# A mixture-of-experts kernel: routed outputs added into a scratch array by accumulating indirect DMAs, with 21 early tiles

## The chip, the cores and the metric

The kernel runs on one core of a Trainium2 chip. Its engines run side by side, each with its own queue: TensorE (PE, with its weight loads as PEld), VectorE (DVE), ScalarE (ACT), GpSimd (POOL) and SyncE (SP), which here only starts DMAs. The metric is the device time of one execution in microseconds (us), the median over runs.

## What is computed

`x` holds 4096 tokens of 512 features (16 sequences of 256). Each goes through a linear layer with a low-rank addition chosen by sequence, then through a shared feed-forward block and the two best of eight experts:

```python
h      = x @ W.T + scal[a] * (x @ A[a].T) @ B[a].T                  # a = adapter of the sequence
shared = (silu(h @ Ws_gate) * (h @ Ws_up)) @ Ws_down                # hidden 704
scores = softmax(h @ W_router); two best experts per token
routed = sum over the two: score * (silu(h @ We_gate[e]) * (h @ We_up[e])) @ We_down[e]    # hidden 352
out    = x + routed + shared
```

## The kernel before, in words

All products are made in halves: each float32 operand is split into a high and a low float16 part, and three of the four products are summed. A tile is 128 tokens; there are T = 32. The shared block is cut into two halves of 352, so that it has the shape of two experts. Weights come as 30 chunks (three kinds for ten "experts", `chunk(q)`); each is loaded in float32 to a landing place (`landing(q)`), summed by ScalarE (`sum_w`), scaled (`scale_w`) and split into high and low parts by ScalarE (`split_w`, L681) and VectorE (`low_w`, L857).

The work runs in four stages.

1. Conditioning: 32 steps, one tile each. `h` is made and written to DRAM in rows (`h_dram`) and transposed (`ht_dram`). 22 chunks (Q1) are prepared beside it, two in three steps.
2. Early shared slots: a slot is one tile through one expert-shaped block: gate and up products (L1294, L1301), their product on VectorE (L1123), a split, a transposition (L1326), the down product (L1346). S1T = 13 early tiles make 26 slots. Beside them VectorE works out the routing, the last 8 chunks are prepared, and GpSimd scatters 4096 x 2 records into `meta_dram` (L546), which gives for each of ET = 71 routed tiles its tokens. The shared result of each early tile, with `x` added, is stored to `part_dram`.
3. Routed slots: 71, one per tile of tokens gathered for one expert. GpSimd copies the index column (L563) and gathers rows of `h_dram` by an indirect DMA (L566); TensorE transposes them (L1182), and ScalarE writes the scaled result to `yout` (L776), which SP stores to `y_dram` (L453).
4. Late shared slots: the other 19 tiles, 38 slots. Beside them GpSimd combines: for each of all 32 tiles it gathers two rows per token from `y_dram` (L590), adds the two (L597), adds the shared result (L600) and stores the tile to the output (L606). One early and one late tile alternate. VectorE adds the down product to `acc` (L1146); SP reloads `acc` with rows of `x` (`load_acc`, L443) once the output store from the same buffer has landed.

`Slot` numbers the slots c = 0 to 134 in this order: N1 is the first routed one, N2 the first late one. In each engine's slot c the down product belongs to slot c - 1. `yout`, `acc`, `ht` and the gather's landing `hin` have two buffers each, so they tie the engines together; all waits are on semaphores named after their event (`s_y`: a routed output written, `s_wfree`: a chunk done, `s_pst`: a partial stored).

## Time and profile before

| | |
|---|---|
| median of three runs | 1107.12 us (1105.16 to 1107.23) |
| the profiled execution | 1113.0 us, of which 1111.5 us are the span from its first to its last instruction |
| TensorE busy | 1027.6 us (92%), weight loads 626.6 us |
| VectorE, ScalarE, GpSimd busy | 571.5, 544.7, 352.0 us |
| mean granted TensorE clock | 0.979 of full |
| DMA | 135.41 MB, 121 GB/s of DRAM traffic over the span |

Read it by stages: a share of busy time over the whole span hides that the four stages have different limits. In the views below a row of the timeline is: start, duration, engine, line, operation, output and input with shapes, count, and in brackets the idle time of the engine just before and what ended it.

### The profile page before, as it was taken

To read this page: it belongs to the slowest core of one execution; us is meant where nothing else is said; L and a number is where in the kernel's file an instruction comes from. 1 tells how busy PE (TensorE), PEld (TensorE's weight loads), DVE (VectorE), ACT (ScalarE), POOL (GpSimd) and SP (SyncE) were. 2 spreads that over 40 slices of the span, in tenths; PEclk is the share of its full clock that TensorE was granted. 3 is DMA by queue.
4 is the path that set the end of the run, shared out by engine and by line. 5 is a ranking of instruction groups with operands and counts; after the bars stand their busy time and mean duration, and the time that the engine had idled before them with its cause. 6 is when DMAs were issued, how large, how long until landed. Compare 5 with 4: busy or idle time off the path is not lost.

```text
span 1111.5 us, 23166 instructions
## 1 busy us (share of the span) xinstructions
PE 1027.6 (92%) x7475; PEld 626.6 (56%) x7476; DVE 571.5 (51%) x1445; ACT 544.7 (49%) x747; POOL 352.0 (32%) x486
## 2 busy tenths in 40 slices
PE   4999999998999699999999999999999988788796
PEld 3566665555555466666666666666665544444453
DVE  6888897586555533333333333333335544444554
ACT  4788788434344355555555555555553322222232
POOL 1000010006773211211112112111105777777743
PEclk9999999999999899999999999999999999999899
DMA  5666776413343122222222222222224444554441
GB/s 162 204 236 229 251 232 225 137 58 111 96 102 77 51 93 75 85 85 75 91 79 79 90 75 86 84 75 93 77 95 133 149 144 141 160 156 147 149 123 57
DMA packets 71939, 135.41 MB, mean 122 GB/s; under 512 B 14504, under 2 KB 24888, under 8 KB 71896
## 3 DMA queue, kind: packets, MB, share of 16 engines
q1 hardware_dynamic: 55320, 87.47, 24.4%
q0 software_dynamic: 16576, 47.36, 14.7%
q8 instruction: 28, 0.46, 0.2%
...
HBM read 87.33 MB, written 47.46 MB: 121 GB/s over the span
## 4 chain that ended last, share of the span: by engine, by line
PE 54%; DVE 14%; POOL 11%; DMA 8%; issue 7%; ACT 4%; SPq 1%; POOLq 1%; DVEq 0%; ACTq 0%
PE ps L1294 19%; PE ps L1346 16%; PE ps L1301 10%; PE ps L1182 3%; DMA wu<-in_x_dram 3%; PE ps L1326 3%; POOL route L590 3%; POOL route L597 3%; PE ps L1175 2%; POOL stage L600 1%; POOL acc L600 1%; DMA out_dram<-stage 1%; DVE wg L829 1%; DVE wg L857 1%; DVE small L788 1%
## 5 line engine op out<-in xcount | busy, mean ns | idle before, releaser
L1294 PE MATMUL ps<-wg,ht 128*128 (+1 forms) x1080 | 326.2, 314 | 0.0
L1294 PE MATMUL ps<-wu,ht 128*128 (+1 forms) x1080 | 325.7, 314 | 0.0
L1346 PE MATMUL ps<-wd,at 128*128 128x512 f16 (+3 forms) x1215 | 294.3, 388 | 3.2 <-ACT at L759 3.1
L1123 DVE SCALAR_TENSOR_TENSOR act<-ps,cu,act 128x352 f32<-128x352 f32 x135 | 78.6, 582 | 363.9 <-ACT act L766 363.8
L770 ACT ACTIVATE a<-act,fsm 128x352 f16<-128x352 f32 x135 | 79.4, 588 | 275.9 <-DVE fsm L804 275.9
L1346 PEld LDWEIGHTS ps<-wd,at 128*128 128x128 f16 (+1 forms) x1215 | 119.6, 100 | 139.7 <-issue 19.8
L759 ACT ACTIVATE at<-ps 128x768 f16<-128x768 f16 x135 | 109.3, 809 | 146.0 <-PE ps L1326 146.0
L1301 PE MATMUL ps<-wu,ht 128*128 (+1 forms) x540 | 166.1, 318 | 0.0
L1301 PE MATMUL ps<-wg,ht 128*128 (+1 forms) x540 | 165.6, 317 | 0.0
L1294 PEld LDWEIGHTS ps<-wg,ht 128*128 128x128 f16 x1080 | 105.9, 98 | 57.2 <-issue 0.3
L1294 PEld LDWEIGHTS ps<-wu,ht 128*128 128x128 f16 x1080 | 106.1, 98 | 56.8 <-issue 0.3
L563 POOL COPY idx<-meta 128x1 int32 (+1 forms) x71 | 13.6, 191 | 323.6 <-PE ps L1182 305.9
L766 ACT ACTIVATE act<-ps,cg 128x352 f32<-128x352 f32 x135 | 74.7, 553 | 64.9 <-PE ps L1301 62.8
L1326 PE MATMUL ps<-ident,a 128*128 128x128 f16 (+1 forms) x810 | 68.2, 221 | 36.7 <-DVE a L1135 36.6
L1135 DVE SCALAR_TENSOR_TENSOR a<-act,fsm,a 128x352 f16<-128x352 f32 x135 | 81.2, 601 | 40.0 <-ACT a L770 40.0
L1175 PE MATMUL ps<-cw,xt 128*128 128x512 f16 x384 | 88.6, 381 | 4.1 <-DVE h L835 4.1
L1326 PEld LDWEIGHTS ps<-ident,a 128*128 128x128 f16 (+1 forms) x810 | 58.4, 107 | 56.8 <-DVE a L1135 45.5
L566 POOL DMA_INDIRECT stage<-h_dram,idx x71 | 69.4, 978 | 53.5 <-POOL idx L563 53.5
L546 POOL DMA_INDIRECT meta_dram<-route,pos x64 | 66.5, 1039 | 62.8 <-DVE pos L1063 43.6
L1146 DVE SCALAR_TENSOR_TENSOR acc<-ps,cy,acc 128x512 f32<-128x512 f32 x64 | 47.7, 746 | 62.5 <-DMA acc<-in_x_dram 58.5
L686 ACT ACTIVATE ht<-ps 128x1024 f16<-128x1024 f16 x71 | 71.8, 1012 | 8.1 <-PE ps L1182 8.1
L590 POOL DMA_INDIRECT route<-y_dram,posb x64 | 63.0, 984 | 35.8 <-POOL posb L586 25.1
...
## 6 DMA issues: line engine op xcount, KB each, us to landing
y_dram<-route SPq DMA_DIRECT2D x71, 256.0 KB, 2.0
wu<-in_x_dram SPq DMA_DIRECT2D x32, 256.0 KB, 4.4
h_dram<-h SPq DMA_DIRECT2D x32, 256.0 KB, 2.5
ht_dram<-hturn SPq DMA_DIRECT2D x32, 256.0 KB, 2.8
ht<-ht_dram SPq DMA_DIRECT2D x32, 256.0 KB, 3.1
acc<-in_x_dram SPq DMA_DIRECT2D x32, 256.0 KB, 3.0
out_dram<-acc POOLq DMA_DIRECT2D x18, 256.0 KB, 2.4
part_dram<-acc SPq DMA_DIRECT2D x13, 256.0 KB, 2.1
```

Source lines behind the costliest of these rows:

```text
L590: pool.indirect_dma_start(out=gathered[k], out_offset=None, in_=y_dram, in_offset=bass.IndirectOffsetOnAxis(ap=posb[:, cols + k:cols + k + ...
L686: nc.scalar.activation(ht[:, s.hpar, :, :, :], p_fth, ACT.Copy).then_inc(s_fht, 1)
L759: nc.scalar.activation(at[:, prev.par, :, :, :], p_at, ACT.Copy).then_inc(s_at, 1)
L766: nc.scalar.activation(act[:, :], p_g[s.par], ACT.Silu, scale=col(cg, s.n)).then_inc(s_silu, 1)
L770: nc.scalar.activation(a16[:, HI, :], act[:, :], ACT.Copy, scale=fsm[:, 2:3]).then_inc(s_ahi, 1)
L1123: V.scalar_tensor_tensor(out=act[:, :], in0=p_u[s.par], scalar=col(cu, s.n), in1=act[:, :], op0=ALU.mult, op1=ALU.mult).then_inc(s_a, 1)
L1135: V.scalar_tensor_tensor(out=a16[:, LO, :], in0=act[:, :], scalar=fsm[:, 2:3], in1=a16[:, HI, :], op0=ALU.mult, op1=ALU.subtract).then_inc ...
L1175: mm = pe.matmul(dst, lhs(k, a_), rhs(k, b_), start=(m == 0), stop=(stop and m == len(parts) - 1))
L1294: pe.matmul(dst[s.par], ht[:, s.hpar, HI, k, :], weights(w, s, e, k, wh), start=(k == 0 and wh == HI), stop=False)
L1301: mm = pe.matmul(dst[s.par], ht[:, s.hpar, LO, k, :], weights(w, s, e, k, HI), start=False, stop=(k == KD - 1))
L1326: mm = pe.transpose(p_at[0:m, a_, k, :], a16[:, a_, k * P:k * P + m], ident16[:, :])
L1346: mm = pe.matmul(p_y[prev.par], at[0:rows, prev.par, a_, k, :], weights(wd, prev, e, k, b_)[0:rows], start=(m == 0), stop=(m == len(parts) ...
```

## The change

- `S1T` goes from 13 to 21 tiles: 42 early slots, 71 routed ones, 22 late ones. The number of slots stays 135.
- `y_dram` and `part_dram` give way to `sum_dram`, float32 rows of all tokens and 128 spare rows. The shared results of early tiles are stored in it; for late tiles GpSimd's queue copies rows of `x` into it by 12 DMAs from DRAM to DRAM at the end of the conditioning stage.
- Each routed tile's output is added to the rows of its tokens by one indirect DMA with an addition (`add_y`), issued from GpSimd. Each waits until the previous one has landed, since a token's two rows lie in two tiles. Empty places of a routed tile go to the spare rows. ScalarE's write to `yout` waits for `s_add` in place of `s_yst`.
- GpSimd's combine stage is gone. Early tiles go from `sum_dram` to the output by 21 DMAs on its queue; late tiles are loaded from `sum_dram` into `acc` in place of `x` by SP, the shared products are added and SP stores them. The first late tile is computed without a start value, and its sums are added on VectorE afterwards. All of this waits for the last addition.
- Chunks: 18 in the conditioning stage (three in five steps), 12 in early slots 8, 10, ..., 26, 30 and 34. There are four landing places in place of two, and loads are issued two slots ahead. The gathers' wait for the last chunk is replaced by one for the tiles' experts (`s_et`); `hin` moves to `route`; the first pieces of `meta_dram` are written from `ht`.

```diff
...
-    S1T = 13
+    S1T = 21
...
-    y_dram = nc.dram_tensor("y_dram", [ET * P, D], F32).ap()
-    part_dram = nc.dram_tensor("part_dram", [S1T * P, D], F32).ap()
+    sum_dram = nc.dram_tensor("sum_dram", [TOKENS + P, D], F32).ap()
...
+        by_kind = [w[:, E - 1, :, :, :].rearrange("p k a d -> p (k a d)").bitcast(F32) for w in (wg, wu, wd)]
...
-        hin = stage[:, 0:2 * D].bitcast(F16).rearrange("p (b a d) -> p b a d", b=2, a=2)
-        part = stage[:, 2 * D:3 * D]
+        first_sum = stage[:, 2 * D:3 * D]
...
+        hin = route[:, 4 * D:6 * D].bitcast(F16).rearrange("p (b a d) -> p b a d", b=2, a=2)
         yout = route[:, 0:2 * D].rearrange("p (b d) -> p b d", b=2)
-        gat = route[:, 2 * D:6 * D].rearrange("p (b s d) -> p b s d", b=2, s=2)
...
         QN = 3 * EX
-        Q1 = 22
-        FIRST = 7
+        Q1 = 18
...
-        sum_step = {q: 3 * (q // 2) - 1 + q % 2 for q in range(Q1)}
-        sum_slot = {q: FIRST + 4 * ((q - Q1) // 2) + q % 2 for q in range(Q1, QN)}
-        sum_slot[QN - 1] += 2
...
+        sum_step = {q: 5 * q // 3 for q in range(Q1)}
+        sum_slot = {q: FIRST + 2 * (q - Q1) for q in range(Q1, QN)}
+        sum_slot[QN - 2] += 2
+        sum_slot[QN - 1] += 4
...
-            for start, end, per, lead in ((N1, N2, 2, 3), (N2, NS, 4, 3)):
+            for start, end, per, lead in ((N1, N2, 2, 3), (N2, NS, 4, 5)):
...
         def landing(q):
-            return stage_late if q % 2 == 0 and q != QN - 1 else stage
+            if q < Q1:
+                return stage_late if q % 2 else stage
+            if q < QN - 3:
+                return by_kind[q % 3]
+            return stage_late if q == QN - 2 else stage
+
+        def same_place(q):
+
+            before = [p for p in range(q) if landing(p) is landing(q) or (landing(p) is stage_late and q % 3 == DOWN and
+                                                                          Q1 <= q < QN - 3)
+                      or (q == QN - 2 and Q1 <= p < QN - 3 and p % 3 == DOWN)]
+            return max(before, default=-1) + 1
...
-                if q >= 2:
-                    sp.wait_ge(s_wfree, q - 1)
+                if q < Q1:
+                    if q >= 2:
+                        sp.wait_ge(s_wfree, q - 1)
+                elif same_place(q):
+                    sp.wait_ge(s_wfree, same_place(q))
...
                 store_ht(t)
-                if t == T - 3:
-                    load_w(Q1 + 1)
...
-            def store_part(s):
+                sp.dma_start(acc[:, s.tpar, :], rows(x_rows, s.tile)).then_inc(s_xin[s.tpar], 16)
+
+            def store_sum(s):
                 sp.wait_ge(s_acc, s.k + 1)
-                dst = part_tiles[s.tile] if isinstance(s.tile, int) else part_tiles[ds(s.tile, 1)].rearrange("a p d -> (a p) d")
-                sp.dma_start(dst, acc[:, s.tpar, :]).then_inc(s_pst[s.tpar], 16)
...
-            def store_y(s):
-                sp.wait_ge(s_y, s.j + 1)
-                dst = y_tiles[s.j] if isinstance(s.j, int) else y_tiles[ds(s.j, 1)].rearrange("a p d -> (a p) d")
-                sp.dma_start(dst, yout[:, s.par, :]).then_inc(s_yst[s.par], 16)
+                sp.dma_start(rows(sum_tiles, s.tile), acc[:, s.tpar, :]).then_inc(s_pst[s.tpar], 16)
...
+            def load_sum(k):
+
+                b = (S1T + k) % 2
+                if k < 2:
+                    sp.wait_ge(s_pst[b], 16 * ((S1T + 1 - b) // 2))
+                else:
+                    sp.wait_ge(s_out[b], 16 * (k // 2))
+                sp.dma_start(acc[:, b, :], sum_tiles[S1T + k]).then_inc(s_xin[b], 16)
+
+            def store_out(k):
+
+                b = (S1T + k) % 2
+                if k == 0:
+                    sp.wait_ge(s_accx, 1)
+                else:
+                    sp.wait_ge(s_acc, 2 * (S1T + k + 1))
+                sp.dma_start(out_rows[S1T + k], acc[:, b, :]).then_inc(s_out[b], 16)
+
+            def load_due(c):
+                for q in range(Q1, QN):
+                    if c == (sum_slot[q] - 2 if q >= Q1 + 3 else 3 + q - Q1):
+                        if q == Q1:
+                            sp.wait_ge(s_hlo, T)
+                            sp.wait_ge(s_rd, 1)
+                        load_w(q)
...
             sp.wait_ge(s_h, T)
             for t in range(2):
                 load_acc(Slot(2 * t))
             for t in range(S1T):
...
+                load_due(2 * t)
+                store_sum(Slot(2 * t + 1))
                 if t + 2 < S1T:
                     load_acc(Slot(2 * t + 4))
-
-            with sp.Fori(0, (ET - 3) // 2) as i:
-                for c in range(N1, N1 + 2):
-                    store_y(Slot(c, i))
+                load_due(2 * t + 1)
...
             load_ht(Slot(N2))
...
             load_ht(Slot(N2 + 2))
...
+
+            sp.wait_ge(s_add, 16 * ET)
+            sp.dma_start(first_sum[:, :], sum_tiles[S1T]).then_inc(s_xr, 16)
+            load_sum(1)
+            for k in range(T - S1T):
+                if k + 2 < T - S1T:
+                    load_ht(Slot(N2 + 2 * k + 4))
+                store_out(k)
+                if k + 2 < T - S1T:
+                    load_sum(k + 2)
+            for b in range(2):
+                sp.wait_ge(s_out[b], 16 * ((T + 1 - b) // 2 - (S1T + 1 - b) // 2))
...
-            zeros = x16[:, :, :, :].rearrange("p b a d -> p (b a d)").bitcast(F32)[:, 0:SLOTS * 4 // P]
-            pool.memset(zeros, 0.0).then_inc(s_z, 1)
-            pool.wait_ge(s_z, 2)
-            pool.dma_start(meta_dram.rearrange("(p j) c -> p (j c)", p=P), zeros).then_inc(s_meta0, 16)
+            pool.memset(empty, 0.0).then_inc(s_z, 1)
+            pool.iota(places.bitcast(I32), [[1, SLOTS // P]], base=0, channel_multiplier=SLOTS // P).then_inc(s_z, 1)
...
+            pool.wait_ge(s_pad0, 1)
+            pool.dma_start(meta_dram.rearrange("(p j) c -> p (j c)", p=P), empty).then_inc(s_meta0, 16)
...
+            for t in range(S1T, T + 1):
+                pool.dma_start(sum_tiles[t], x_rows[t % T]).then_inc(s_sum0, 16)
             pool.wait_ge(s_rt, T)
...
-            pool.wait_ge(s_wfree, QN)
+            pool.wait_ge(s_et, 1)
...
-                col = meta[:, s.j, 0:1] if isinstance(s.j, int) else \
-                    meta[:, ds(s.j, 1), 0:1].rearrange("p a c -> p (a c)")
+                col = meta[:, s.j, 3:4] if isinstance(s.j, int) else \
+                    meta[:, ds(s.j, 1), 3:4].rearrange("p a c -> p (a c)")
                 pool.tensor_copy(idx[:, s.hpar:s.hpar + 1], col.bitcast(I32)).then_inc(s_ix, 1)
...
+            def add_y(s):
+
+                pool.wait_ge(s_y, s.j + 1)
+                if s.c > N1:
+                    pool.wait_ge(s_add, s.j * 16)
+                pool.nop(nofuse=True)
+                col = meta[:, s.j, 0:1] if isinstance(s.j, int) else \
+                    meta[:, ds(s.j, 1), 0:1].rearrange("p a c -> p (a c)")
+                pool.tensor_copy(idy[:, s.par:s.par + 1], col.bitcast(I32)).then_inc(s_iy, 1)
+                pool.wait_ge(s_iy, s.j + 1)
+                pool.nop(nofuse=True)
+                pool.indirect_dma_start(
+                    out=sum_dram, out_offset=bass.IndirectOffsetOnAxis(ap=idy[:, s.par:s.par + 1], axis=0),
+                    in_=yout[:, s.par, :], in_offset=None, compute_op=ALU.add).then_inc(s_add, 16)
+
+            for c in range(N1, N1 + 5):
                 gather_h(Slot(c))
-            with pool.Fori(0, (ET - 3) // 2) as i:
-                for c in range(N1 + 3, N1 + 5):
+            pool.wait_ge(s_sum0, 16 * (T + 1 - S1T))
+            for b in range(2):
+                pool.wait_ge(s_pst[b], 16 * ((S1T + 1 - b) // 2))
+            gather_h(Slot(N1 + 5))
+            add_y(Slot(N1))
+            with pool.Fori(0, (ET - 6) // 2) as i:
+                for c in range(N1 + 6, N1 + 8):
                     gather_h(Slot(c, i))
-
-
-            pool.wait_ge(s_yst[0], 16 * ((ET + 1) // 2))
-            pool.wait_ge(s_yst[1], 16 * (ET // 2))
...
-            def rows_of(t, gathered, cols, i, s_idx, before, landed):
...
-            def add_rows(t, total, s_total, count, gathered, i, s_sum, before, stored):
...
-            def fetch_late(k, i=None):
...
-            def sum_late(k, i=None):
...
-            def add_before(k):
...
-            def fetch_early(k, i=None):
...
-            def sum_early(k, i=None):
...
+                    add_y(Slot(c - 5, i))
+            gather_h(Slot(N2 - 1))
+            for c in range(N2 - 6, N2):
+                add_y(Slot(c))
+
+            pool.wait_ge(s_add, 16 * ET)
+            for t in range(S1T):
+                pool.dma_start(out_rows[t], sum_tiles[t]).then_inc(s_oute, 16)
             pool.wait_ge(s_oute, 16 * S1T)
...
-                for q in due(sum_slot, c - 2):
+                for q in due(sum_slot, c - 3):
                     split_w(q)
                 for q in due(sum_slot, c):
                     sum_w(q)
...
                     if prev.c >= N1 + 2:
-                        a.wait_ge(s_yst[prev.par], yst_before(prev))
+                        a.wait_ge(s_add, (prev.j - 1) * 16)
                     nc.scalar.activation(yout[:, prev.par, :], p_y[prev.par], ACT.Copy,
...
-                for q in due(sum_slot, c - 1):
+                for q in due(sum_slot, c - 2):
                     scale_w(q)
-                for q in due(sum_slot, c - 2):
+                for q in due(sum_slot, c - 3):
                     low_w(q)
...
                 if c == N1 - 1:
                     tile_coefs(cu, UP)
                     tile_coefs(cd, DOWN)
-
-            def slot(s, prev):
-                if s and s.c == N1:
-
                     v.wait_ge(s_metain, 16)
                     for table, k in ((cg, 1), (cu, 1), (cd, 2)):
                         V.tensor_tensor(table[:, N1:N2], table[:, N1:N2], meta[:, :, k], ALU.mult).then_inc(s_coef, 1)
                     v.wait_ge(s_coef, 15)
+
+            def slot(s, prev):
                 if s:
                     n = s.n + 1
                     v.wait_ge(s_silu, n)
...
                 if prev and prev.shared:
                     v.wait_ge(s_dn, prev.n + 1)
                     v.wait_ge(s_cy, prev.n + 1)
-                    if prev.c == NS - 2:
-                        v.wait_ge(s_addb, 2)
-                    elif prev.half == 0:
-                        v.wait_ge(s_xin[prev.tpar], 16 * (prev.tq + 1))
+                    if prev.c == N2:
+                        v.wait_ge(s_pst[prev.tpar], 16 * (S1T // 2))
+                        V.tensor_scalar(acc[:, prev.tpar, :], p_y[prev.par], col(cy, prev.n), None, ALU.mult
+                                        ).then_inc(s_acc, 1)
                     else:
-                        v.wait_ge(s_acc, prev.k)
-                    V.scalar_tensor_tensor(out=acc[:, prev.tpar, :], in0=p_y[prev.par], scalar=col(cy, prev.n),
-                                           in1=acc[:, prev.tpar, :], op0=ALU.mult, op1=ALU.add).then_inc(s_acc, 1)
+                        if prev.half == 0:
+                            loads = prev.tq + 1 - (not prev.first and prev.tpar == S1T % 2)
+                            v.wait_ge(s_xin[prev.tpar], 16 * loads)
+                        else:
+                            v.wait_ge(s_acc, prev.k)
+                        V.scalar_tensor_tensor(out=acc[:, prev.tpar, :], in0=p_y[prev.par], scalar=col(cy, prev.n),
+                                               in1=acc[:, prev.tpar, :], op0=ALU.mult, op1=ALU.add).then_inc(s_acc, 1)
+                    if prev.c == N2 + 2:
+                        v.wait_ge(s_xr, 16)
+                        v.wait_ge(s_acc, 2 * (S1T + 1))
+                        V.tensor_tensor(acc[:, S1T % 2, :], acc[:, S1T % 2, :], first_sum[:, :], ALU.add).then_inc(s_accx, 1)
...
```

## Rows read from the trace of the kernel before

**Rows 1.** Busy time by stage: conditioning, early shared slots, routed slots, late shared slots

```profile
0.00:199.30 199.30, 179.94 (x1642) 114.97 (x1644) 158.16 (x339) 150.35 (x174) 16.26 (x38) 1.00 0.68 220
...
199.30:385.90 186.60, 164.41 (x1065) 97.91 (x1064) 116.22 (x306) 78.34 (x108) 76.01 (x78) 0.95 0.32 88
...
385.90:834.70 448.80, 448.37 (x3309) 279.43 (x3307) 162.81 (x499) 241.78 (x352) 77.72 (x134) 1.00 0.26 83
...
834.70:1099.50 264.80, 230.92 (x1444) 132.72 (x1443) 130.66 (x295) 72.79 (x112) 181.40 (x235) 0.95 0.46 141
```

**Rows 2.** Timeline, VectorE, the gate-times-up product (L1123), one per slot, chosen slots

```profile
199.28 0.58 DVE L1123 SCALAR_TENSOR_TENSOR act<-ps,cu,act 128x352 f32<-128x352 f32 x1 [3.34 <-ACT act L766]
...
267.81 0.58 DVE L1123 SCALAR_TENSOR_TENSOR act<-ps,cu,act 128x352 f32<-128x352 f32 x1 [0.34 <-ACT act L766]
...
353.75 0.58 DVE L1123 SCALAR_TENSOR_TENSOR act<-ps,cu,act 128x352 f32<-128x352 f32 x1 [2.38 <-ACT act L766]
...
359.75 0.58 DVE L1123 SCALAR_TENSOR_TENSOR act<-ps,cu,act 128x352 f32<-128x352 f32 x1 [2.19 <-ACT act L766]
...
377.92 0.58 DVE L1123 SCALAR_TENSOR_TENSOR act<-ps,cu,act 128x352 f32<-128x352 f32 x1 [11.00 <-ACT act L766]
...
385.87 0.58 DVE L1123 SCALAR_TENSOR_TENSOR act<-ps,cu,act 128x352 f32<-128x352 f32 x1 [0.75 <-ACT act L766]
...
828.80 0.58 DVE L1123 SCALAR_TENSOR_TENSOR act<-ps,cu,act 128x352 f32<-128x352 f32 x1 [3.04 <-ACT act L766]
...
834.66 0.58 DVE L1123 SCALAR_TENSOR_TENSOR act<-ps,cu,act 128x352 f32<-128x352 f32 x1 [3.04 <-ACT act L766]
...
1099.50 0.58 DVE L1123 SCALAR_TENSOR_TENSOR act<-ps,cu,act 128x352 f32<-128x352 f32 x1 [1.72 <-ACT act L766]
```

**Rows 3.** Timeline, ScalarE, early stage: first and last of three waits for a chunk

```profile
275.27 1.38 ACT L675 ACTIVATE wg<-wd 128x1408 f16<-128x1408 f32 x1 [5.26 <-DMA wd<-in_L_ffn_We_gate_dram]
...
333.15 1.38 ACT L675 ACTIVATE wu<-wd 128x1408 f16<-128x1408 f32 x1 [3.50 <-DMA wd<-in_L_ffn_We_up_dram]
```

**Rows 4.** Timeline, where the routed stage is entered: GpSimd, then TensorE

```profile
365.42 0.77 POOL L563 COPY idx<-meta 128x1 int32<-128x1 int32 x1 [17.65 <-DVE wd L857]
...
370.42 1.03 PE L1182 MATMUL ps<-ident,stage 128*128 128x128 f16 x8 [9.35 <-DMA stage<-h_dram,idx]
```

**Rows 5.** Timeline, late stage: GpSimd's output stores, and VectorE's sum

```profile
878.75 0.60 POOL L606 DMA_DIRECT2D out_dram<-acc  x1 [0.70 <-POOL acc L600]
...
894.22 0.60 POOL L606 DMA_DIRECT2D out_dram<-acc  x1 [0.72 <-POOL acc L600]
...
914.96 0.75 DVE L1146 SCALAR_TENSOR_TENSOR acc<-ps,cy,acc 128x512 f32<-128x512 f32 x1 [5.53 <-DMA acc<-in_x_dram]
```

**Rows 6.** Timeline, TensorE, conditioning stage: three successive steps' first products

```profile
97.98 2.76 PE L1175 MATMUL ps<-cw,xt 128*128 128x512 f16 x12
...
103.62 2.76 PE L1175 MATMUL ps<-cw,xt 128*128 128x512 f16 x12 [0.26 <-DVE h L835]
...
108.84 2.75 PE L1175 MATMUL ps<-cw,xt 128*128 128x512 f16 x12
```

**Rows 7.** Timeline, routed stage, one slot: GpSimd's gather, then ScalarE's routed output

```profile
602.71 0.19 POOL L563 COPY idx<-meta 128x1 int32 x1 [4.39 <-PE ps L1182]
...
603.65 0.98 POOL L566 DMA_INDIRECT stage<-h_dram,idx  x1 [0.75 <-POOL idx L563]
...
603.02 0.67 ACT L776 ACTIVATE route<-ps,cy 128x512 f32<-128x512 f32 x1
```

**Rows 8.** DMA issues by line: count, KB each, median us from issue to landing

```profile
y_dram<-route SPq DMA_DIRECT2D x71, 256.0 KB, 2.0
...
wd<-in_L_ffn_We_gate_dram SPq DMA_DIRECT2D x4, 704.0 KB, 5.2
...
stage<-h_dram,idx POOLq DMA_INDIRECT x71, 3.7
...
route<-y_dram,posb POOLq DMA_INDIRECT x64, 3.5
```

142 lines of the change are left out of this document (28 added, 114 removed).

## The prediction, on record before the result was known

> **What bounds the kernel now.** I read the busy time by stage first [rows 1]. The stages are conditioning (0 to 199.3 us), early shared slots (to 385.9), routed slots (to 834.7) and late shared slots (to 1099.5); 12.0 us of ending follow. In the routed stage TensorE is busy for 448.4 of 448.8 us at the full clock: there only fewer slots or shorter ones would help, and the change alters neither. In the late stage it is busy for 230.9 of 264.8 us and the granted clock is 0.95, so between full speed and half of it part of the time; in the early stage 164.4 of 186.6 us, again at 0.95. In the conditioning stage it is busy for 179.9 of 199.3 us at 1.00, and some of the rest is the start of the kernel. So the time to be won lies in stages two and four.
>
> The second view is the timeline of VectorE's product, one row per slot [rows 2]. The nine rows are slots 0, 11, 23, 24, 25, 26, 96, 97 and 134. The reader is to see the distance between neighbours: 5.86 us from slot 96 to 97, which I take as the price of a shared slot where TensorE waits for nothing. Against it:
> - Slots 0 to 24: 160.5 us for 24 slots, 140.6 at 5.86. Excess 19.8.
> - Slot 24 to 25: 18.17, excess 12.3. Slot 25 to 26: 7.95, excess 2.1.
> - Slots 97 to 134: 264.8 us for 37 slots, 216.8 at 5.86. Excess 48.0.
> - Routed slots 26 to 97: 448.8 for 71, or 6.32 each (they have a transposition more).
>
> The third view is who waited for whom at these places. In the early stage ScalarE waits three times for the landing of a weight chunk, first 5.26, last 3.50 us [rows 3]: a chunk can only be loaded when one of two landing places is free. Before slot 25 TensorE stands 9.35 us for the first gather, which GpSimd had held back for 17.65 us, until VectorE was done with the last chunk [rows 4]; so the metadata had been there since about 365.4 - 17.7 = 347.8. In the late stage GpSimd's stores of late tiles are 15.5 us apart [rows 5], where two slots need 11.7: GpSimd serves an early tile between two late ones. VectorE waits 5.53 us for `acc` to be reloaded [rows 5], which SP starts only when GpSimd's store has landed. **GpSimd sets the pace of the late stage.**
>
> **The change part by part.**
>
> Late stage. The combine work of GpSimd goes, and with it the wait for `acc`. What is late next: the chain on SP for one `acc` buffer, store and reload. A store of 256 KB lands in 2.0 us, a gather of that size in 3.7 [rows 8]; taking the latter for the reload gives 5.7, and from the second sum of tile k to the first of tile k + 2 there are three slots, 17.6 us. VectorE gets one more addition in all, about its 0.75 us [rows 5], in a slot with room. I cost the rest at nothing: 48.0 us go. The eight tiles (16 slots) that move to the early stage cost 5.86 a slot on either side.
>
> The late stage has a new start: SP waits for the last of 71 additions, then loads sums. The last routed output is written in slot 97; the addition needs GpSimd's 1.9 us and its landing, the load 3.7, some 10 us in all; the first loaded sum is needed in slot 100, some 17 us later. So the cover is 7 us. At the same moment 21 copies, 256 KB each, start on GpSimd's queue; if they double the load's 3.7 us the cover still holds. They end long before the last slot: 21 issues of 0.60 us (the nearest row for an issue of a plain DMA [rows 5]) against 22 slots of 5.86. Price if the cover is gone: 0 to 10 us.
>
> Entry of the routed stage. The gathers no longer wait for the last chunk, and 42 slots after 199 us the metadata of 347.8 us is 90 us old. So 12.3 + 2.1 go, except that the coefficients of the routed tiles are still worked out on VectorE in the last early slots; I leave 1.0. Gain 13.4.
>
> Early stage. The waits for landings go: chunks are loaded two slots ahead, that is some 8 us before ScalarE sums them (SP is held by the gate products of the slot before), and a chunk lands in 5.2 us [rows 8]. Cover 2 to 3 us; without it up to 12 chunks x 1 us. What stays is the work. A chunk where nothing waits for landing shows in slot 23 to 24 [rows 2]: 6.00 us, 0.14 too many. Twelve give 1.7. Routing stays as it is: slots 0 to 11 take 68.5 us, 4.1 over 64.5 [rows 2]. One chunk now meets the tile table in slot 11, which I put at 1.7, a little under the 2.1 of slot 25 to 26, where VectorE had such tables to work out beside its slot. Sum 7.5 where there was 19.8: gain 12.3.
>
> Conditioning. Successive steps begin 5.64 and 5.22 us apart, and the longer one begins after a wait for VectorE [rows 6]; two chunks in three steps make one step long. With 18 chunks instead of 22 that is at most 0.42 x 32 / 3 = 4.5 us to win; I take 2.2. Against it stand the 12 copies from DRAM to DRAM, issued on GpSimd's queue near the end of the stage while the DMA share is 0.68 [rows 1]: 0 to 3 us, taken at nothing, since the last rows of `x` are in by then. GpSimd's own issues, 12 x 0.60 us, end before the routing needs it.
>
> Routed stage: **the unknown.** GpSimd's issues are covered: an index copy of 0.19, 0.75 of wait, an issue of 0.98 [rows 7], so 1.9 us per gather and as much per addition, 3.8 of 6.32. But each addition waits for the landing of the one before, so the chain per slot is 0.19 + 0.75 + L, where L is an addition from issue to landing. It fits if L is at most 5.4. ScalarE writes `yout` at 603.02 just as GpSimd begins its gather at 602.71 [rows 7], and needs the buffer two slots later, which is looser than the chain. Behind the waiting addition stands the next gather, which has almost two slots of slack. The gathers themselves stay one per slot. No row shows an accumulating DMA. Below, a plain store: 2.0. Above, a gather followed by another, since rows are read and then written at scattered places: 3.7 + 3.5 = 7.2 [rows 8]. The nearest row is the gather of 256 KB from scattered rows, 3.7, plus the second read: 256 KB more at the stage's rate, 83 GB/s at a share of 0.26 [rows 1], so 319 GB/s and 0.8 us. I take 4.5. Then nothing is lost.
>
> The Trainium skill, DMA: Bandwidth & Descriptors, section Rules for kernel authors, speaks against this change: an accumulating DMA beside another access of the same bytes loses data, so the earlier DMA's semaphore must be waited for. That is why L lies in the chain in full.
>
> **The sum** against the profiled span: 48.0 + 13.4 + 12.3 + 2.2 = 75.9 us; 1111.5 - 75.9 = 1035.6, with the 1.5 us around the span 1037. The profiled execution took 1113.0, the median is 1107.12; so I predict 1107.1 - 75.9 = 1031.
>
> **The rivals.**
> A. Covers fail: landings of chunks are late again, or the sums' first loads are behind the 21 copies. For it: SP's order has held loads back before [rows 3]. Price 8 to 20 us: 1039 to 1051, about 1045.
> B. The addition is a read and then a write, each landing in full: 3.7 + 2.0 = 5.7 [rows 8]. The chain is then 6.64, 0.32 over the slot, x 71 = 23 us: 1054. With L between 5.4 and 6.4 the kernel ends between 1031 and 1107. The Trainium skill's page DMA: Bandwidth & Descriptors, section Anatomy of one DMA — SWDGE (gpsimd) path, gives a fixed cost of about 2 us, most of it the write's receipt; an estimate by it for an accumulation that pays it twice comes to the same 5.7.
> C. Slower: the chain of additions becomes the bound of the routed stage. The place is GpSimd's wait for `s_add`. The gain per slot to be eaten is 75.9 / 71 = 1.07, so it decides from L = 6.32 + 1.07 - 0.94 = 6.45. At 7.2 the chain is 8.14, 1.82 over, x 71 = 129 us: 1160. For it: nothing in the trace shows how fast the DMA engines add, and the rows are scattered. Against it: only one such DMA is in flight, and the share of the DMA engines in this stage is 0.26.
> D. The change doesn't do what it says: if late slots still waited, now for `s_add`, half of the 48 us would stay: 1055. Every late reload hangs on the last addition only once, so this is unlikely.
>
> **How the numbers follow.** The forecast, 1023 to 1039, has a chance of 0.54; A 0.13, B 0.17, C 0.13, D 0.03. The low end, 1021, takes in a full gain of 4.5 in the conditioning stage and an early stage with no excess beyond routing. The range reaches through A, D and most of B, to L of about 6.1: 1021 to 1084. A measurement here can tell about 0.2% (2.2 us) from no change. Only B and C reach that border: faster 0.84, same 0.02, slower 0.14.
>
> **What would show each step.** The product's rows: 5.86 us between late slots; no slot over 8 us in the early stage after slot 2; slot 41 to 42 under 8 us; 6.32 to 6.35 between routed slots. An addition lands in about 4.5 us, and GpSimd's idle time before it is short. If the routed slots are longer than 6.4, the rows before the index copy will name the addition's landing as what ended the wait, and TensorE's clock will be below 1.00 there: B or C. If ScalarE waits for chunks or VectorE for `acc`, it is A.

## The result, and the profile after

The changed kernel takes 1045.22 us, median of three runs (1042.27 to 1046.28), against 1107.12 us for the kernel before on the same chip: a ratio of 0.944, 95% interval 0.9406 to 0.9475. That is 61.9 us faster, where 76 were forecast. The time lies inside the range of 1021 to 1084, 14 us above the forecast. The profiled execution took 1045.22 us, of which 1043.5 us are the span.

The first view is again the busy time by stage of the changed kernel, cut where its stages begin (conditioning, 42 early slots, 71 routed, 22 late). The columns are as in [rows 1]: the stretch and its length in us, then busy us (and instructions) of TensorE, of its weight loads, VectorE, ScalarE and GpSimd, then the granted clock, the share of the DMA engines and their GB/s.

```profile
0.00:199.67 199.67, 180.85 (x1641) 116.00 (x1643) 149.60 (x327) 139.34 (x162) 19.91 (x47) 0.99 0.66 218
199.67:454.34 254.67, 250.73 (x1698) 152.78 (x1696) 172.18 (x446) 120.90 (x168) 76.66 (x78) 1.00 0.34 103
454.34:903.36 449.02, 448.44 (x3310) 279.53 (x3308) 162.96 (x498) 241.78 (x352) 204.96 (x274) 1.00 0.45 81
903.36:1032.07 128.71, 124.77 (x821) 74.56 (x819) 61.93 (x168) 41.56 (x64) 11.97 (x23) 0.99 0.33 108
```

In the early and the late stage TensorE, which was busy for 88% and 87% of the time in [rows 1], is now busy for 98% and 97%, and the granted clock went from 0.95 to 1.00 and 0.99. The routed stage has the length it had. The timeline of VectorE's product (L1085 now, [rows 2] before) gives the slots; these are slots 0, 41, 42, 113, 118, 119 and 134 of the changed kernel.

```profile
199.67 0.58 DVE L1085 SCALAR_TENSOR_TENSOR act<-ps,cu,act 128x352 f32<-128x352 f32 x1 [3.80 <-ACT act L727]
...
446.40 0.58 DVE L1085 SCALAR_TENSOR_TENSOR act<-ps,cu,act 128x352 f32<-128x352 f32 x1 [1.02 <-ACT act L727]
454.34 0.58 DVE L1085 SCALAR_TENSOR_TENSOR act<-ps,cu,act 128x352 f32<-128x352 f32 x1 [0.75 <-ACT act L727]
...
903.36 0.58 DVE L1085 SCALAR_TENSOR_TENSOR act<-ps,cu,act 128x352 f32<-128x352 f32 x1 [3.04 <-ACT act L727]
...
932.89 0.58 DVE L1085 SCALAR_TENSOR_TENSOR act<-ps,cu,act 128x352 f32<-128x352 f32 x1 [2.59 <-ACT act L727]
944.35 0.58 DVE L1085 SCALAR_TENSOR_TENSOR act<-ps,cu,act 128x352 f32<-128x352 f32 x1 [6.37 <-ACT act L727]
...
1032.07 0.58 DVE L1085 SCALAR_TENSOR_TENSOR act<-ps,cu,act 128x352 f32<-128x352 f32 x1 [2.18 <-ACT act L727]
```

Held against the prediction's own terms, in us of the span ("predicted" is what the prediction's terms make of each stage):

| stage | predicted | measured | difference |
|---|---|---|---|
| start to slot 0 | 199.3 - 2.2 = 197.1 | 199.7 | +2.6 |
| slots 0 to 42, entry included | 42 x 5.86 + 7.5 + 1.0 = 254.6 | 254.7 | +0.1 |
| slots 42 to 113, routed | 448.8 | 449.0 | +0.2 |
| slots 113 to 134, late | 21 x 5.86 = 123.1 | 128.7 | +5.6 |
| ending | 12.0 | 11.4 | -0.6 |
| span | 1035.6 | 1043.5 | +7.9 |

Two places carry the difference: the end of the conditioning stage, and slot 118 to 119, which takes 944.35 - 932.89 = 11.46 us.

**Slot 119.** GpSimd's timeline of the changed kernel shows the last addition and, behind it, the 21 copies to the output.

```profile
907.23 1.56 POOL L601 DMA_INDIRECT sum_dram<-route,idy  x1 [0.74 <-POOL idy L598]
912.08 10.22 POOL L622 DMA_DIRECT2D out_dram<-sum_dram  x21 [3.28 <-DMA sum_dram<-route,idy]
```

SP's own queue, and TensorE, some microseconds later:

```profile
925.06 0.34 SPq L472 DMA_DIRECT2D out_dram<-acc  x1
934.45 0.32 SPq L463 DMA_DIRECT2D acc<-sum_dram  x1
934.82 0.43 SPq L441 DMA_DIRECT2D ht<-ht_dram  x1
...
937.93 0.47 PE L1264 MATMUL ps<-wg,ht 128*128 128x352 f16 x1 [3.94 <-DMA ht<-ht_dram]
```

SP stores the first late tile at 925.06 and, before it reloads the buffer (L463), waits until the store has landed: at 934.45, 9.4 us later, where such a store takes 2.0 by its median. Behind that wait stands the load of the next transposed tile (L441), and TensorE stands 3.94 us for it. The windows 920 to 930 and 930 to 940 us of the changed kernel show what the store met: the DMA engines are full (share 1.01 and 344 GB/s), and then TensorE is busy for 6.06 of 10 us and the granted clock falls to 0.88.

```profile
920.00:930.00 10.00, 10.00 (x65) 5.89 (x63) 6.20 (x17) 3.09 (x5) 2.30 (x5) 1.00 1.01 344
930.00:940.00 10.00, 6.06 (x35) 3.12 (x34) 3.33 (x9) 1.95 (x3) 0.00 (x0) 0.88 0.43 146
```

**End of the conditioning stage.** TensorE's timeline of the changed kernel has the first products of the last three steps, and of the middle one the product that waits; behind it stands ScalarE's row of that moment, from its own timeline:

```profile
174.96 2.75 PE L1145 MATMUL ps<-cw,xt 128*128 128x512 f16 x12
180.17 2.75 PE L1145 MATMUL ps<-cw,xt 128*128 128x512 f16 x12
...
186.50 1.31 PE L1145 MATMUL ps<-xt,lat 128*128 128x128 f16 x12 [2.72 <-ACT xt L654]
...
188.72 3.42 PE L1145 MATMUL ps<-cw,xt 128*128 128x512 f16 x12
```

```profile
184.51 1.02 ACT L673 ACTIVATE hturn<-ps 128x1024 f16<-128x1024 f16 x1 [6.02 <-DMA ht_dram<-hturn]
```

In the kernel before, TensorE's timeline has the same three steps so:

```profile
179.02 2.76 PE L1175 MATMUL ps<-cw,xt 128*128 128x512 f16 x12 [0.56 <-DVE h L835]
184.24 2.75 PE L1175 MATMUL ps<-cw,xt 128*128 128x512 f16 x12
189.01 2.75 PE L1175 MATMUL ps<-cw,xt 128*128 128x512 f16 x12
```

So the lighter load of chunks had won 4.06 us by 174.96, and the step from 180.17 to 188.72 (8.55 us instead of 4.77) gave all but 0.29 back: ScalarE stood 6.02 us for `ht_dram`'s store to land, while the 12 copies of `x`, issued from 173.2 us on, were under way.

**The additions.** Part 6 of the page, the changed kernel, and then GpSimd's timeline in the routed stage at a place where it runs behind:

```profile
out_dram<-sum_dram POOLq DMA_DIRECT2D x21, 256.0 KB, 8.0
sum_dram<-in_x_dram POOLq DMA_DIRECT2D x12, 256.0 KB, 6.9
...
out_dram<-acc SPq DMA_DIRECT2D x11, 256.0 KB, 2.0
```

```profile
705.48 0.18 POOL L598 COPY idy<-meta 128x1 int32 x1 [0.71 <-DMA sum_dram<-route,idy]
706.44 1.60 POOL L601 DMA_INDIRECT sum_dram<-route,idy  x1 [0.78 <-POOL idy L598]
...
711.37 0.18 POOL L598 COPY idy<-meta 128x1 int32 x1 [0.24 <-DMA sum_dram<-route,idy]
712.34 1.60 POOL L601 DMA_INDIRECT sum_dram<-route,idy  x1 [0.79 <-POOL idy L598]
```

From the issue at 706.44 to the wait's end at 711.37 are 4.9 us (5.1 for the one before, issued at 700.38): L is 5.0, not 4.5. The chain is 712.34 - 706.44 = 5.90 us (6.06 for the one before) and fits into the slot of 6.32 with 0.3 to 0.4 to spare. The issue itself takes 1.60 us, that of a gather 1.00.

### The profile page after: what moved, and what is told of

Its sections match the earlier page's. It is cut to its first block, busy times and chain, and to the rows that moved or that the text cites. A ratio compares the mean times of both kernels' runs of the same rounds, so it can differ in the third digit from the quotient of the medians.

```text
span 1043.5 us, 22611 instructions
## 1 busy us (share of the span) xinstructions
PE 1010.4 (97%) x7483; PEld 624.7 (60%) x7484; DVE 550.4 (53%) x1447; ACT 545.0 (52%) x747; POOL 313.5 (30%) x422
## 4 chain that ended last, share of the span: by engine, by line
PE 74%; DVE 13%; DMA 8%; ACT 2%; SPq 1%; issue 1%; ACTq 0%; DVEq 0%
PE ps L1264 28%; PE ps L1316 23%; PE ps L1271 14%; DMA wu<-in_x_dram 5%; PE ps L1296 4%; PE ps L1152 3%; DVE wg L788 1%; PE ps L1145 1%; DVE small L749 1%; DVE h L794 1%; DVE wg L818 1%; DVE wu L818 1%; DMA ht_dram<-hturn 1%; DMA out_dram<-acc 1%; DVE wg L786 1%
## 5 line engine op out<-in xcount | busy, mean ns | idle before, releaser
L1316 PE MATMUL ps<-wd,at 128*128 (+3 forms) x1215 | 286.5, 381 | 3.2 <-ACT at L720 3.2
L1085 DVE SCALAR_TENSOR_TENSOR act<-ps,cu,act 128x352 f32<-128x352 f32 x135 | 78.8, 584 | 361.8 <-ACT act L727 361.6
L601 POOL DMA_INDIRECT sum_dram<-route,idy x71 | 113.4, 1598 | 56.6 <-POOL idy L598 54.8
L1097 DVE SCALAR_TENSOR_TENSOR a<-act,fsm,a 128x352 f16<-128x352 f32 x135 | 79.0, 585 | 45.7 <-ACT a L731 45.7
L585 POOL DMA_INDIRECT route<-h_dram,idx x71 | 71.0, 1000 | 55.7 <-POOL idx L582 50.5
L749 DVE TENSOR_REDUCE fsm<-act 128x1 f32<-128x352 f32 x135 | 70.2, 520 | 4.7
```

The lines of the kernel that those rows point to most:

```text
L601: pool.indirect_dma_start(out=sum_dram, out_offset=bass.IndirectOffsetOnAxis(ap=idy[:, s.par:s.par + 1], axis=0), in_=yout[:, s.par, :], i ...
L749: return V.tensor_reduce(o, src, axis, ALU.max, apply_absolute_value=True)
L1085: V.scalar_tensor_tensor(out=act[:, :], in0=p_u[s.par], scalar=col(cu, s.n), in1=act[:, :], op0=ALU.mult, op1=ALU.mult).then_inc(s_a, 1)
L1097: V.scalar_tensor_tensor(out=a16[:, LO, :], in0=act[:, :], scalar=fsm[:, 2:3], in1=a16[:, HI, :], op0=ALU.mult, op1=ALU.subtract).then_inc ...
L1316: mm = pe.matmul(p_y[prev.par], at[0:rows, prev.par, a_, k, :], weights(wd, prev, e, k, b_)[0:rows], start=(m == 0), stop=(m == len(parts) ...
```

## The experiments

Twelve kernels ran after the changed one, in three groups; those of a group share a chip and the runs of the kernel before, whose medians were 1109.41 us (runs 1 to 4), 1107.25 us (runs 5, 6, 8, 10) and 1111.68 us (runs 7, 9, 11, 12). The theory: the missing 8 us of span are the two bursts of copies on GpSimd's queue; the additions cost nothing because their chain is just shorter than a slot. Rivals: the second half of each stage is late for another reason (routing, chunks, sums), or the additions do cost something.

**1. The changed kernel again.**

> The changed kernel once more, as the measure for the three beside it. The profiled execution gained 1111.5 - 1043.5 = 68.0 us of span, the medians 61.9. If the profiled execution of the kernel before was 6 us longer than its usual ones by chance of that execution, this run gives a median of 1042 to 1046 and a span of its profile within 3 us of 1043.5. If chips or sessions differ instead, the ratio to the kernel before moves away from 0.944.

Measured: 1047.88 us (1044.21 to 1051.63), ratio 0.9448 (0.9419 to 0.9477). Slot 0 at 199.99, late excess over 21 x 5.86 of 5.4 us (it lies in slots 117 and 119), routed stage 448.7. The span of the profile, 1043.0, is as expected; the median is 2 us above the 1042 to 1046, as that of the kernel before is 2.3 us above its first one, and the ratio is the same. So it repeats, stage by stage, and is what the next three are held against.

**2. The copies of `x` later**: issued when the routing's result is back, not at the end of conditioning.

```diff
-            for t in range(S1T, T + 1):
-                pool.dma_start(sum_tiles[t], x_rows[t % T]).then_inc(s_sum0, 16)
             pool.wait_ge(s_rt, T)
...
             pool.wait_ge(s_et, 1)
+            for t in range(S1T, T + 1):
+                pool.dma_start(sum_tiles[t], x_rows[t % T]).then_inc(s_sum0, 16)
```

> The 12 copies of x into the sums are issued after the metadata has come back (about 350 us) and not at the end of the conditioning stage. Theory: they delayed the stores of h there, TensorE's last conditioning step began 8.55 us after the one before in place of 5.2, and the whole gain of the lighter conditioning stage (4.1 us ahead at its step 29) went. Then slot 0 comes at about 195.5 to 196.5 in place of 199.67 and the median falls by 3.5 to 4.5 us. Rival: the step is long for another reason (the last chunk, or the loads for slot 0), and nothing changes, within 1 us.

Measured: 1041.46 us (1040.26 to 1042.71), ratio 0.9389 (0.9363 to 0.9414), 6.4 us below run 1. Slot 0 at 194.94. TensorE's timeline of this kernel, the last three steps of conditioning, then GpSimd's timeline where the copies went:

```profile
174.33 2.75 PE L1145 MATMUL ps<-cw,xt 128*128 128x512 f16 x12
179.54 2.75 PE L1145 MATMUL ps<-cw,xt 128*128 128x512 f16 x12
184.66 2.76 PE L1145 MATMUL ps<-cw,xt 128*128 128x512 f16 x12 [0.20 <-DVE h L794]
```

```profile
358.54 5.86 POOL L573 DMA_DIRECT2D sum_dram<-in_x_dram  x12 [10.61 <-DMA meta<-meta_dram]
```

The long step is gone: the three begin 5.2 and 5.1 us apart. Slot 0 is now 4.3 us earlier than before the change (2.9 in run 4, 3.9 in run 11), close to the 4.5 that the prediction gave as the most. By slot 0 that is 5.05 us less than in run 1; the medians differ by 6.4, more than the 3.5 to 4.5 expected, and run 1 spreads over 7 us, so the 5 us of the stage are the safer figure. At 358.5 us, in the middle of the early stage, the same burst costs nothing that can be seen (early excess 6.9 us, 6.8 in run 1; in the kernels with this schedule of chunks, run 10 aside, it lies between 6.2 and 9.2).

**3. The output copies one at a time.**

```diff
             for t in range(S1T):
+                if t:
+                    pool.wait_ge(s_oute, t * 16)
                 pool.dma_start(out_rows[t], sum_tiles[t]).then_inc(s_oute, 16)
```

> Each of the 21 copies to the output waits for the landing of the one before. Theory: the burst of 21 kept the store of the first late tile from landing for 9.4 us, and the reload and the next load of h stand behind it on SP's queue; slot 118 to 119 took 11.46 us. Then that slot takes 5.9 and the median falls by 5 to 6 us; a copy alone lands in 3 to 4 us, 21 of them in 80 to 100 us, before the last slot. Rival: the delay is SP's order alone (the load of h behind the wait for the store) and a burst matters little: then slot 119 stays over 8 us.

Measured: 1041.19 us (1039.49 to 1042.36), ratio 0.9387 (0.9362 to 0.9413), 6.7 us below run 1. The late excess is 0.02 us, and the ending fell from 11.0 us in run 1 to 9.7; the two make 6.6. SP's queue of this kernel, and its window from 920 to 930 us:

```profile
927.02 0.34 SPq L472 DMA_DIRECT2D out_dram<-acc  x1
929.08 0.32 SPq L463 DMA_DIRECT2D acc<-sum_dram  x1
```

```profile
920.00:930.00 10.00, 10.00 (x69) 6.01 (x67) 5.24 (x13) 3.32 (x5) 1.46 (x3) 1.00 0.32 106
```

The first store lands in 2.1 us where it took 9.4, a copy in 2.8 us where it took 8.0, and the share is 0.32 in place of 1.01. Every late slot now takes 5.86 us. The Trainium skill, DMA: Bandwidth & Descriptors, section Rules for kernel authors, says that spreading DMAs over several issuing engines doesn't help, since all run on the same 16 DMA engines and interleave. By that rule, the trace agrees: the delayed store was SP's, the copies were GpSimd's. What another order on SP's queue would have saved with the burst in place, the load of `ht` ahead of the wait for the store, no run shows.

**4. Both.**

> Both edits. If the two losses are independent, the gains add up: 9 to 10 us below the changed kernel, a median of about 1035 to 1036. If one hides the other or a third wait takes over, less than 8.

Measured: 1035.62 us (1033.94 to 1040.74), ratio 0.9347 (0.9319 to 0.9375), 12.3 us below run 1, nearly the sum of runs 2 and 3 (13.1), where 9 to 10 were expected: the losses are independent. Its span of 1032.2 us is 3.4 below the one that the prediction worked out.

**5. A plain indirect write in place of the addition.** The additions are left out; a token keeps one of its two routed rows only.

```diff
-                    in_=yout[:, s.par, :], in_offset=None, compute_op=ALU.add).then_inc(s_add, 16)
+                    in_=yout[:, s.par, :], in_offset=None).then_inc(s_add, 16)
```

> The indirect DMA writes the routed rows instead of adding them, so the sums are left out of the output; everything else, the waits too, stays. It measures what the addition itself costs. Of the changed kernel the last addition is issued at 907.23 and its landing releases GpSimd at 912.08: L about 4.6 us, and its issue takes 1.6 us against 1.0 of a gather. Theory (the chain of additions, 0.93 + L = 5.5, lies 0.8 us under the slot of 6.35): L falls to 3.3 to 3.8, the issue to 1.0, and the time stays within 2 us of the changed kernel. Rival (the addition already holds the routed stage at places): the routed stage falls below 448.6 us.

Measured: 1050.45 us (1049.03 to 1054.76), ratio 0.9502 (0.9476 to 0.9529). A plain indirect write is issued in 1.00 us and lands in 2.8, so the addition costs 0.6 us more on GpSimd and 2.2 us more to the landing; I had expected a landing of 3.3 to 3.8. Yet the kernel isn't faster: its routed stage took 456.9 us, 7.9 more. GpSimd's timeline in this kernel:

```profile
702.28 0.99 POOL L585 DMA_INDIRECT route<-h_dram,idx  x1 [0.76 <-ACT route L737]
...
704.26 1.00 POOL L601 DMA_INDIRECT sum_dram<-route,idy  x1 [0.78 <-POOL idy L598]
```

GpSimd waits for no landing here, so a faster write had nothing to give. Why every second slot takes 6.6 us instead of 6.3 stays open. The view of waits by line shows only that TensorE's weight loads of the transposition stand idle on their own issue for 28.2 us in 68 places, against 13.2 in 36 of the changed kernel; no run tests it.

**6. One more GpSimd operation in the chain**, 1.27 us on a dead buffer, between the landing of one addition and the next.

```diff
                 pool.nop(nofuse=True)
+                pool.tensor_tensor(stage[:, 0:D], stage[:, 0:D], stage[:, D:2 * D], ALU.add).then_inc(s_more, 1)
+                pool.wait_ge(s_more, s.j + 1)
+                pool.nop(nofuse=True)
```

> One addition of 512 columns on GpSimd (1.27 us in the combine stage of the kernel before) is put between the landing of one accumulating DMA and the index copy of the next, with the wait for it. Theory: the chain per slot grows from 5.5 to 6.8 or 6.9 us, over the 6.35 of a routed slot; the routed slots become 6.8 to 6.9 us long, 71 x 0.5 = 32 to 40 us more, a median of 1080 to 1088. That would place the point from which the additions bind at L of about 5.4. Rival (the chain has more slack, since the next gather and the buffers leave two slots): the time grows by less than 5 us.

Measured: 1124.55 us (1121.75 to 1126.37), ratio 1.0161 (1.0133 to 1.0188). GpSimd's timeline of this kernel:

```profile
704.38 1.26 POOL L597 TENSOR_TENSOR stage<-stage 128x512 f32<-128x512 f32 x1 [1.50 <-DMA sum_dram<-route,idy]
705.86 0.18 POOL L602 COPY idy<-meta 128x1 int32 x1 [0.22 <-POOL stage L597]
706.82 1.62 POOL L605 DMA_INDIRECT sum_dram<-route,idy  x1 [0.78 <-POOL idy L602]
...
711.85 1.26 POOL L597 TENSOR_TENSOR stage<-stage 128x512 f32<-128x512 f32 x1 [1.40 <-DMA sum_dram<-route,idy]
```

The period is 711.85 - 704.38 = 7.47 us, and it is the chain: 1.26 + 0.22 + 0.18 + 0.78 and 5.03 for the landing. The routed stage takes 517.1 us, 68.1 more, and the additions that end late go with another 8.5 us in the late stage (slot 117: 13.8 us). I had expected a chain of 6.8 to 6.9 us and a median of 1080 to 1088: L was put at 4.6 and not 5.0, and the 0.22 us of wait behind the new operation were left out. The run brings about rival C of the prediction: with 1.5 us more in the chain (1.26 + 0.22) the kernel is 1.6% slower than before the change.

**7. The same operation, with the index copy ahead of the wait**, to tell the chain from GpSimd's load as a whole, which is the same as in run 6. Against run 6:

```diff
                 pool.wait_ge(s_y, s.j + 1)
-                if s.c > N1:
-                    pool.wait_ge(s_add, s.j * 16)
-                pool.nop(nofuse=True)
-                pool.tensor_tensor(...).then_inc(s_more, 1)
-                pool.wait_ge(s_more, s.j + 1)
                 pool.nop(nofuse=True)
...
                 pool.wait_ge(s_iy, s.j + 1)
+                if s.c > N1:
+                    pool.wait_ge(s_add, s.j * 16)
+                pool.nop(nofuse=True)
+                pool.tensor_tensor(...).then_inc(s_more, 1)
+                pool.wait_ge(s_more, s.j + 1)
                 pool.nop(nofuse=True)
```

> e5_chain_plus (one more GpSimd operation of 1.27 us between the landing of one addition and the issue of the next), but with the 0.93 us of index copy done ahead of the wait for the landing. Theory 1 (the routed stage of e5_chain_plus ran at the period of the chain landing to landing, 5.03 + 1.26 + 0.22 + 0.18 + 0.78 us, about 7.47; only what stands between landing and next issue counts): the chain becomes about 6.5 to 6.7, the routed slots take 6.5 to 6.7 us instead of 7.28, and the kernel takes 1055 to 1075 us. Rival (the slots of e5_chain_plus were longer because GpSimd as a whole had more work, or by its sharing of a port with VectorE): no change, 1121 to 1127 us.

Measured: 1098.80 us (1097.07 to 1099.74), ratio 0.9879 (0.9836 to 0.9922); routed stage 491.3 us, 6.92 a slot. GpSimd's timeline:

```profile
698.23 1.27 POOL L602 TENSOR_TENSOR stage<-stage 128x512 f32<-128x512 f32 x1 [1.13 <-DMA sum_dram<-route,idy]
700.29 1.61 POOL L605 DMA_INDIRECT sum_dram<-route,idy  x1 [0.78 <-POOL stage L602]
...
705.30 1.26 POOL L602 TENSOR_TENSOR stage<-stage 128x512 f32<-128x512 f32 x1 [1.22 <-DMA sum_dram<-route,idy]
```

The direction is that of the chain, the size isn't what I expected (1055 to 1075 us). I had taken 0.93 us out of it; only 0.40 went, the copy's 0.18 and 0.22 of wait. The other 0.78 us aren't the copy's: they stand between whatever the issue waits for and the issue. So the chain is 5.01 + 1.26 + 0.78 = 7.05, and 705.30 - 698.23 = 7.07. That both runs keep the period of their own chain, with the same work on GpSimd (busy for 291.0 and 292.2 us in the routed stage), rules out its load as the cause.

**8. The additions alone**: the old schedule (13 early tiles, 22 chunks in conditioning, the other 8 at their old slots, two landing places, loads as before), with the additions, the direct copies and no combine stage.

```diff
-    S1T = 21
+    S1T = 13
...
-        Q1 = 18
-        FIRST = 8
+        Q1 = 22
+        FIRST = 7
...
-        sum_slot = {q: FIRST + 2 * (q - Q1) for q in range(Q1, QN)}
-        sum_slot[QN - 2] += 2
-        sum_slot[QN - 1] += 4
+        sum_slot = {q: FIRST + 4 * ((q - Q1) // 2) + q % 2 for q in range(Q1, QN)}
+        sum_slot[QN - 1] += 2
```

> The additions and no combine stage, but with 13 early tiles, 22 chunks in the conditioning stage and 8 in early slots, two landing places and the old times of the chunks. Theory: the late stage gives nearly its whole 48 us without the new schedule, and the schedule is worth some 13 us in the early stage (waits for chunks, 19.8 against 6.5 of excess) and 4 in the conditioning stage, less what the entry keeps: a median of 1058 to 1066. Rival (the 21 early tiles are what frees the late stage): late slots stay longer than 6.5 us and the time is above 1075.

Measured: 1070.68 us (1067.04 to 1071.76), ratio 0.9666 (0.9639 to 0.9693). The late stage of 38 slots has an excess of 0.04 us where it was 48.0, so the late gain is the combine stage's going, with what the additions bring in its place, and not the schedule's; the burst of output copies, 13 here, makes no late slot long. In its early stage 29.2 us of excess stay, against 32.1 of the kernel before (19.8 + 12.3); I had expected 19.8 and a median of 1058 to 1066. Slot 0 comes only at 208.93: 20 copies of `x` instead of 12, and ScalarE waits 11.19 us where it waited 6.02.

```profile
206.01 1.02 ACT L669 ACTIVATE hturn<-ps 128x1024 f16<-128x1024 f16 x1 [11.19 <-DMA ht_dram<-hturn]
```

By ratio the additions alone are worth 3.3% (37 us) and the schedule of tiles and chunks another 2.2% (0.9666 - 0.9448, 24 us), of which 9 us are the later slot 0.

**9. The additions alone, without bursts**: run 8 with the edits of runs 2 and 3.

> e6_additions_alone (the accumulating DMAs with the old schedule of 13 early tiles, weight chunks at their old places and two landings) with the x copies issued after the routing result is back and the output copies issued one at a time. Theory 1 (the 9 us by which the first slot of e6_additions_alone began late, and some of the early stage's excess, were the burst of 20 copies): the first slot starts at 199 to 201 us instead of 208.9, and the kernel takes 1058 to 1062 us. Its difference to e3_both, 22 to 27 us, is then what the new schedule of tiles and chunks is worth alone (early stage's excess 29.2 against 6.2 us). Rival (the burst was not the cause and the entry waits for something else): 1068 to 1071 us as before, the first slot still near 209.

Measured: 1071.29 us (1067.72 to 1074.88), ratio 0.9627 (0.9591 to 0.9663): no better than run 8 beyond what the two groups can tell, where 1058 to 1062 us were expected. It takes 35 us more than run 11 on the same chip, where 22 to 27 were expected. Slot 0 did come at 200.44, as expected, and the 8.5 us were lost again by slot 25. The timelines of GpSimd and of TensorE there:

```profile
357.32 9.67 POOL L569 DMA_DIRECT2D sum_dram<-in_x_dram  x20 [7.96 <-DMA meta<-meta_dram]
...
367.99 1.03 POOL L581 DMA_INDIRECT route<-h_dram,idx  x1 [0.80 <-POOL idx L578]
```

```profile
379.86 1.01 PE L1150 MATMUL ps<-ident,route 128*128 128x128 f16 x8 [11.88 <-DMA route<-h_dram,idx]
```

The burst wasn't gone, it was moved: with 13 early tiles the routed stage begins just there, so 9.67 us of issues stand ahead of the first gather, which then lands among the copies, and TensorE waits 11.88 us for it (5.58 in run 8). With 21 early tiles slot 42 begins some 86 us after the copies have been issued (364.4 and 450.1 us in run 2). What remains of the loss lies at the chunks (waits for their landings of 5.81, 4.42 and 4.68 us, 4.99, 2.39 and 2.45 in run 8); what sets these wasn't tried.

**10. Loads of chunks one slot later.** For the first three chunks, which the changed kernel loads in slots 3, 4 and 5, it is four to six slots.

```diff
-                    if c == (sum_slot[q] - 2 if q >= Q1 + 3 else 3 + q - Q1):
+                    if c == sum_slot[q] - 1:
```

> Each chunk of the early slots is loaded one slot later (one slot ahead of its sum in place of two or more), with the four landing places kept. Theory (it is the early issue that ended ScalarE's waits for chunks): SP reaches the load after the slot's sum has been asked for, ScalarE waits 3 to 5 us for most of the 12 chunks and the early stage grows by 20 to 45 us, 1065 to 1090. Rival (one slot ahead is enough, the old waits came from two chunks loaded side by side): less than 8 us.

Measured: 1172.57 us (1171.49 to 1173.76), ratio 1.0593 (1.0572 to 1.0614). The early excess is 132.4 us, (132.4 - 6.5) / 12 = 10.5 more for each chunk; 20 to 45 us in all were expected. ScalarE's and SP's timelines of this kernel, at one chunk:

```profile
260.79 1.38 ACT L636 ACTIVATE wg<-wg 128x1408 f16<-128x1408 f32 x1 [8.51 <-DMA wg<-in_L_ffn_We_gate_dram]
```

```profile
253.59 0.32 SPq L454 DMA_DIRECT2D sum_dram<-acc  x1
255.61 0.33 SPq L450 DMA_DIRECT2D acc<-in_x_dram  x1
256.04 0.38 SPq L387 DMA_DIRECT2D wg<-in_L_ffn_We_gate_dram  x1
```

The load stands behind SP's wait for the partial's store, so it starts only at 256.04 and ScalarE, and with it all engines, waits 8.51 us. The cover that the prediction put at 2 to 3 us is real and not larger than one slot: this is the nearest thing here to its rival A in the early stage, and its price per chunk is ten times the 1 us that I had put there, because the edit moves the load behind two more steps of SP's queue, the partial's store and `acc`'s load, as the rows show.

**11. The kernel of run 4 again**, on the chip of the last group.

> The kernel of e3_both once more, so that the three kernels beside it are compared on one chip. Expected: within 0.3% of its first result, 1032 to 1039 us.

Measured: 1036.23 us (1035.58 to 1037.20), ratio 0.9316 (0.9285 to 0.9347).

**12. Run 4 with the coefficients of the routed tiles worked out over four slots** instead of two.

```diff
-                if c == N1 - 2:
+                if c == N1 - 5:
...
-                if c == N1 - 1:
+                if c == N1 - 4:
                     tile_coefs(cu, UP)
+                if c == N1 - 3:
                     tile_coefs(cd, DOWN)
+                if c == N1 - 2:
```

> e3_both, with the coefficients of the routed tiles worked out over the four slots 37 to 40 instead of the two slots 40 and 41. Theory 1 (the 7.94 us between the starts of slots 41 and 42, against 6.32 for its neighbours, is VectorE's crowded work of these two slots): slot 42 follows slot 41 after about 6.3 us, and the kernel is 1.6 to 2 us faster than e3_both, about 1033.5. Rival (the work only moves, and the excess of about 1.6 us appears in slots 38 to 41; or the excess belongs to the first gathers of the routed stage): the same time as e3_both within 0.5 us.

Measured: 1037.16 us (1035.37 to 1037.83), ratio 0.9320 (0.9288 to 0.9351): the same as run 11. Slot 41 to 42 takes 6.24 us in place of 7.94, and slot 37 to 38 takes 7.21. From slot 37 to slot 43 it is 37.2 us, 37.1 in run 11. The rival was right: this is VectorE's work, wherever it stands.

## Why the prediction was right, and where it missed

- **Faster, and why: right.** The late stage lost its excess of 48.0 us because GpSimd's combine work went (run 8 shows it with the old schedule of tiles and chunks).
- **Late stage, -48.0: mis-sized, -42.4 measured.** The step that failed is the cover at the late start. The prediction asked only whether the first load of sums would be late behind 21 copies, and let them double its 3.7 us. That load was indeed in time. But the burst lasted on until two slots later and met SP's first store, of which it said nothing; it landed in 9.4 us instead of 2.0, and behind SP's wait for it stood the load of `ht`. That is the neighbour of rival A's mechanism, which stood there with 8 to 20 us and a chance of 0.13: the same burst, but another transfer, and 5.6 us. Run 3 takes it away whole.
- **Conditioning, -2.2: wrong, +0.4 measured.** "Taken at nothing" for the 12 copies failed. The gain was 4.1 us, near the upper bound that was worked out, and the copies took it back, through the store of `ht_dram`, for whose landing ScalarE waits. The reason that was given, that the last rows of `x` are in by then, looked at the loads of the stage and not at its stores. Run 2 shows both halves. The profile of before had a number that should have warned: a DMA share of 0.68 [rows 1], beside which 3 MB are to be read and 3 MB written at once. From 173.8 to 190.0 us the share is 0.90 in the changed kernel and 0.46 in run 2.
- **Early stage and entry, -12.3 and -13.4: right to 0.1 us in sum** (254.7 against 254.6), and that close by luck, since two terms missed and cancelled. The entry's 1.0 us was 7.94 - 5.86 = 2.1. Slots 0 to 41 have an excess of 6.5, not 7.5: slots 0 to 11 have 2.7 where the prediction kept the 4.1 of before as routing, though in the kernel before a first pair of chunks (slots 7 and 8) stood among them. Slot 11 to 12, with 1.8, and slots 12 to 41, with 2.0, are near their 1.7 each. One wait for a chunk's landing is left, of 1.50 us. In other kernels with this schedule the early excess goes up to 9.2. Slot 41 to 42 stays under the 8 us named, and run 12 says that its 2.1 us can't be had by moving work.
- **Routed stage, 0: right, with L mis-sized.** L is 5.0, not 4.5; the chain is 5.9 to 6.1 of 6.32 us. The border named was L = 5.4, so it held by 0.4 us. Rival B's 5.7 is 0.7 too high. The prediction's estimate by the Trainium skill, DMA: Bandwidth & Descriptors, section Anatomy of one DMA — SWDGE (gpsimd) path, was worked out too high: that section's fit is 2.0 us and the bytes at 436 GB/s, 2.6 us for 256 KB, so an estimate for paying it twice is 5.2 us and not 5.7, and the measured 5.0 is 0.2 below it. Rival C's rule (chain above slot, times 71) is confirmed in form by runs 6 and 7: 7.47 - 6.32 = 1.15, x 71 = 82 in run 6, where 68.1 were measured in the stage (its slots have their full length only from about slot 52 on, when the buffers' lead is used up) and 8.5 in the late stage; 7.07 - 6.32 = 0.75, x 71 = 53 in run 7, where 42.3 (full length from about slot 55 on) and 7.8 were measured. One sign named for B and C didn't show: the granted clock stayed at 1.00 in the routed stage of both runs.
- **From the profile to the median: failed.** The sum gave 1037 for a profiled execution, and I shifted it to 1031 because the profiled execution of before was 5.9 us above its median. The one of the changed kernel took 1045.2, exactly its median, and that of run 1 lies 3 us below its own. The other runs of the kernel before reach from 1104.0 to 1119.0 us, so 1113.0 was one draw of its own spread and no offset that another kernel inherits. This step is 6 of the 14 us; the two bursts are the rest.
